# Late head pairs of two self-attentions laid out by DMA through a DRAM scratch, and maxima split on GpSimd

**Profiler page.** How to read it: one execution, slowest core, us unless ns; L and a number is a source line. 1 busy time by engine, 2 the same in 40 slices (tenths; PEclk the granted TensorE clock), 3 DMA queues, 4 the chain that set the end, 5 groups by cost and what they waited for, 6 DMA issues and landing times. The chain is left out here.

```text
span 436.5 us, 6669 instructions; the slowest of 8 cores (433.6 to 436.5 us)
## 1 busy us (share of the span) xinstructions
PE 375.2 (86%) x2312; PEld 213.9 (49%) x2312; DVE 255.6 (59%) x780; ACT 226.0 (52%) x472; POOL 71.7 (16%) x85
## 2 busy tenths in 40 slices
PE   4899999779977979878769999973999999897994
PEld 2454655324563441212124777662446556536794
DVE  5886875246865688986045232435676776255554
ACT  2487889238856244667725434311685676013521
POOL 7000000160034000000028990005000000023001
PEclk9999999899999997999995999995999999999999
DMA  3630000047900000000006000001810000000000
GB/s 60 102 17 1 2 2 2 0 150 151 276 6 1 0 2 1 3 2 3 1 0 194 0 2 0 2 0 36 238 53 1 2 2 0 2 0 2 0 2 12
DMA packets 26267, 14.48 MB, mean 33 GB/s; under 512 B 10925, under 2 KB 24314, under 8 KB 26234
## 3 DMA queue, kind: packets, MB, share of 16 engines
q1 hardware_dynamic: 25802, 13.86, 13.3%
q10 hardware_dynamic: 432, 0.20, 0.2%
HBM read 13.79 MB, written 0.13 MB: 32 GB/s over the span
## 5 line engine op out<-in xcount | busy, mean ns | idle before, releaser
L1374 DVE TENSOR_REDUCE c_NM<-ps_s 128x1 f32<-128x512 f32 x64 | 40.7, 684 | 6.3 <-PE ps_s L1192 6.1
L618 DVE CUSTOM_DVE_ANT_0 a_PR<-ps_s,a_TAB 128x128 f32<-128x128 f32 (+1 forms) x64 | 28.8, 488 | 11.6 <-PE ps_s L476 11.1
L555 ACT ACTIVATE a_PR<-a_PR,a_NM 128x128 f32<-128x128 f32 (+1 forms) x64 | 31.5, 554 | 2.1 <-DVE a_NM L624 2.1
L2287 PEld LDWEIGHTS ps_t<-expert_weights,f_HT 128*128 128x128 f32 x256 | 29.7, 192 | 3.3 <-issue 3.3
L2346 DVE SCALAR_TENSOR_TENSOR X<-ps_t,GATE,X 128x128 f32<-128x128 f32 x32 | 9.0, 344 | 36.9 <-PE ps_t L2287 36.9
L2322 ACT ACTIVATE f_HT<-ps_s,small_L_ffn_b 128x512 f32<-128x512 f32 x26 | 17.9, 689 | 23.5 <-PE ps_s L2261 23.5
L2287 PE MATMUL ps_t<-expert_weights,f_HT 128*128 128x128 f32 x256 | 29.7, 275 | 0.0
L2399 POOL TENSOR_SCALAR BH<-DIST 128x640 f32<-128x640 f32 x16 | 29.2, 1833 | 0.7
L1313 ACT ACTIVATE c_PT<-ps_t 128x512 f32<-128x512 f32 x42 | 23.8, 601 | 7.5 <-PE ps_t L1210 5.5
L2261 PE MATMUL ps_s<-XT,expert_weights 128*128 128x512 f32 x52 | 26.9, 651 | 0.0
L491 PE MATMUL ps_t<-ident,a_PR 128*128 128x128 f32 x160 | 25.4, 282 | 1.3 <-DVE a_PT L609 0.4
(11 more groups left out here) (418 smaller groups left out, 759.6 us busy)
## 6 DMA issues: line engine op xcount, KB each, us to landing
expert_weights<-in_L_ffn_w SPq DMA_DIRECT2D x16, 256.0 KB, 6.3
expert_weights<-in_L_ffn_w SPq DMA_DIRECT2D x24, 128.0 KB, 3.5
small_L_ffn_b<-in_L_ffn_b SPq DMA_DIRECT2D x1, 512.0 KB, 5.9
e_Wk<-in_L_xattn_Wk SPq DMA_DIRECT2D x1, 512.0 KB, 3.9
e_Wv<-in_L_xattn_Wv SPq DMA_DIRECT2D x1, 512.0 KB, 5.0
e_Wq<-in_L_xattn_Wq SPq DMA_DIRECT2D x1, 512.0 KB, 6.8
e_Wo<-in_L_xattn_Wo SPq DMA_DIRECT2D x1, 512.0 KB, 7.5
d_Wq<-in_L_attn_Wq SPq DMA_DIRECT2D x1, 512.0 KB, 4.5
```

Source lines behind the costliest of these rows:

```text
L555: nc.scalar.activation(PR[:, n % (LEAD + 1), qt, 0:k], PR[:, n % (LEAD + 1), qt, 0:k], ACT.Exp, bias=NM[:, n % (LEAD + 1), qt:qt + 1]).the ...
L618: rel.inc(nc.vector.tensor_tensor_reduce(out=PR[:, n % (LEAD + 1), qt, 0:k], in0=c.ps_s[:, qt, 0:k], in1=TAB[:, QT * P - k:], scale=1.0, s ...
L1374: nc.vector.tensor_reduce(NM[:, u % 2, j, qt:qt + 1], MBANKS[m % 3], AX.X, ALU.max, negate=True).then_inc(s_max, 1)
L2287: mm = nc.tensor.matmul(c.ps_t[:, e % 2, q * P:(q + 1) * P], HT[:, e % 2, ch, q * P:(q + 1) * P], w.W2[:, e, ch, :], start=(ch == 0), stop ...
```

**Old kernel.**

| what | value |
|---|---|
| time, median of 2 runs | 441.13 us (438.29 to 443.97) |
| profiled execution | 438.18 us, span 436.5 us on core 4 |
| spans of the 8 cores | 433.6 to 436.5 us |
| busy in the span | PE 375.2 us (86%), DVE 255.6 (59%), ACT 226.0 (52%), POOL 71.7 (16%) |
| tag a, 24 to 28 us: busy of 4 us | PE 3.76, DVE 3.14, ACT 3.32, POOL 0 |
| tag a, 40 to 60 us: busy of 20 us | PE 19.76, DVE 14.66, ACT 17.10 |
| tag c, 160 to 170 us: busy of 10 us | PE 8.13, DVE 8.82, ACT 2.53; granted clock 0.66 |
| tag c, 170 to 180 us: busy of 10 us | PE 7.52, DVE 8.89, ACT 6.36; granted clock 1.00 |
| tag c, 200 to 210 us: busy of 10 us | PE 7.51, DVE 3.60, ACT 7.95 |

**Computes.**

```python
# tag a
scores = jnp.einsum('bhqd,bhkd->bhqk', q, k) * a_k
scores = jnp.where(causal, -jnp.inf, scores)
attn = jax.nn.softmax(scores / np.sqrt(hd), axis=-1)
ctx = jnp.einsum('bhqk,bhkd->bhqd', attn, v)
return ctx @ Wo + bo
...
# tag c
scores = jnp.einsum('bqhd,bkhd->bhqk', q, k) / jnp.sqrt(jnp.float32(dh)).astype(x.dtype)
probs = jax.nn.softmax(scores, axis=-1)
ctx = jnp.einsum('bhqk,bkhd->bqhd', probs, v).reshape(B, T, D)
return ctx @ w_o + b_o
```

**Modification.** In both attentions SyncE stores the three parts of queries and keys to a DRAM scratch (six stores), and then fills pairs 2 and up of QS and KS from it: 28 loads for pairs 2 and 3 and 28 for pairs 4 to 7, each of eight partitions with 1 KB for each pair, and four loads for the last eight rows of the stacks. TensorE waits for a whole set of 28 before the first score that reads it: head 4 and head 8 in tag a, tiles 16 and 32 in tag c. The matmuls and the copies that made these stacks are gone. In tag a the loads of later weights are issued behind all of these. In tag c the split of the maxima runs on GpSimd, and the first group's rows of maxima are issued from ScalarE's queue, the others from SyncE's.

```diff
@@ -40,6 +40,7 @@
 MAXROW = PRODUCTS * HD8
 QUERY_PRODUCTS = (slice(0, 3), slice(3, 6), slice(6, 7))
 KEY_PRODUCTS = (slice(0, 7, 3), slice(1, 7, 3), slice(2, 7, 3))
+LATE_PAIRS = (range(2, 4), range(4, PAIRS))
 NE = 8
 HID0 = 512
...
@@ -162,7 +164,10 @@
                 nc.gpsimd.memset(c.CTT[:, KC:], 0.0)
                 nc.gpsimd.memset(c.neghalf[:, :], -0.5)
                 nc.gpsimd.memset(c.NOUGHT[:, :], 0.0)
+                nc.gpsimd.memset(c.KEYTAIL[:, :], 0.0).then_inc(made, 1)
                 make_line(pool)
+                pool.wait_ge(made, 3)
+                nc.gpsimd.memset(c.KEYTAIL[0:NPART, :], 1.0)
             @block.tensor
             def _(pe):
...
@@ -309,6 +314,47 @@
     return mm
+def lay_rows(sp, kept, w, dst, products, pairs, laid):
+    of = kept.rearrange("w i (u e d) s -> w i e d u s", e=2, d=HD8)
+    pairs = slice(pairs[0], pairs[-1] + 1)
+    for part in range(NPART):
+        for head in range(2):
+            for product in range(PRODUCTS)[products[part]]:
+                r = head * HROWS + product * HD8
+                sp.dma_start(dst[r:r + HD8, pairs, :], of[w, part, head, :, pairs, :]).then_inc(laid, 16)
+def lay_last_rows(sp, dst, src, laid):
+    for head in range(2):
+        sp.dma_start(dst[head * HROWS + MAXROW:(head + 1) * HROWS, 2:, :],
+                     src[0:HROWS - MAXROW, :].rearrange("p (a s) -> p a s", a=1).broadcast_to(
+                         [HROWS - MAXROW, PAIRS - 2, S])).then_inc(laid, 16)
+def lay_stacks(c, sp, kept, QS, KS, PARTS, KEY_TAIL, ready, stored, laid, tails):
+    for part in range(NPART):
+        for w in range(2):
+            ready(part, w)
+            sp.dma_start(kept[w, part], PARTS[:, w, part, :]).then_inc(stored, 16)
+    lay_last_rows(sp, QS, c.NOUGHT, tails)
+    lay_last_rows(sp, KS, KEY_TAIL, tails)
+    sp.wait_ge(stored, 16 * 2 * NPART)
+    for r, pairs in enumerate(LATE_PAIRS):
+        for w, (stack, products) in enumerate(((QS, QUERY_PRODUCTS), (KS, KEY_PRODUCTS))):
+            lay_rows(sp, kept, w, stack, products, pairs, laid[r])
+def wait_stacks(engine, laid, tails, r):
+    engine.wait_ge(laid[r], 16 * 2 * 2 * PRODUCTS)
+    engine.wait_ge(tails, 16 * 4)
 def keep_clock(c, bank, n):
...
@@ -451,21 +511,18 @@
             @block.tensor
             def _(pe):
                 def queries(u):
-                    if u > 1:
-                        pe.wait_ge(s_qout, 2)
-                        pe.wait_ge(s_kout, u)
                     replicate(c, parts[0], c.SELQ, u, stack_bank(FIRST_Q, u)).then_inc(s_q, 1)
                 def stack_keys(u):
-                    if u >= 2:
-                        pe.wait_ge(s_qout, u + 1)
                     replicate(c, parts[1], c.SELK, u, stack_bank(FIRST_K, u)).then_inc(s_k, 1)
                 def score_pair(n, pair):
-                    pe.wait_ge(s_qout, n // 2 + 1)
-                    pe.wait_ge(s_kout, n // 2 + 1)
+                    if n < 4:
+                        pe.wait_ge(s_qout, n // 2 + 1)
+                        pe.wait_ge(s_kout, n // 2 + 1)
+                    elif pair == 0 and n in (4, 8):
+                        wait_stacks(pe, laid, s_tails, n // 4 - 1)
                     if n:
                         pe.wait_ge(maxed, 2 * (n - 1) + pair + 1)
                     for qt in (2 * pair, 2 * pair + 1):
...
@@ -527,12 +584,8 @@
                     for pair in range(2):
                         if n + LEAD < H:
                             score_pair(n + LEAD, pair)
-                        if pair and n + 2 < PAIRS:
-                            stack_keys(n + 2)
                         turn(n, 2 * pair)
                         turn(n, 2 * pair + 1)
-                        if pair == 0 and n + 2 < PAIRS:
-                            queries(n + 2)
                     if j == 0 and t >= 2:
                         group_end_pe(c, pe, t - 2, s_ct, s_ctx, s_ftr, CT4)
                     if j < 3 and t:
...
@@ -1135,25 +1181,41 @@
             return dict(zip(order[1:], order))
         user_before = shared_uses()
+        laid = (s_laid1, s_laid2)
+        def lay_maxima(queue, t):
+            for e in range(2):
+                r, rows = HROWS * e + MAXROW, NPART * TILES // 2
+                queue.dma_start(QS[r:r + NPART, 2 * t:2 * t + 2, :].rearrange("a w (k q) -> a w k q", q=P),
+                                NMT[e * rows:(e + 1) * rows, t % 2, :]).then_inc(s_row, 16)
         def shared_bank_free(pe, use):
             if use in user_before:
                 kind, n = user_before[use]
-                emptied = {"q": s_qout, "k": s_kout, "n": s_nm, "t": s_ctx}[kind]
+                emptied = {"n": s_nm, "t": s_ctx}[kind]
                 pe.wait_ge(emptied, n + 1)
         with nc.Block() as block:
             @block.sync
             def _(sp):
+                def ready(part, w):
+                    if part < 2:
+                        sp.wait_ge(s_part, 2 * part + w + 1)
+                    else:
+                        sp.wait_ge(s_less, 2 + w + 1)
+                lay_stacks(c, sp, kept, QS, KS, PARTS, c.KEYTAIL, ready, s_stored, laid, s_tails)
                 operands.lay_parts(sp)
-                for t in range(GROUPS):
+                sp.wait_ge(s_tails, 16 * 4)
+                for t in range(1, GROUPS):
                     sp.wait_ge(s_nm, t + 1)
-                    for e in range(2):
-                        r, rows = HROWS * e + MAXROW, NPART * TILES // 2
-                        sp.dma_start(QS[r:r + NPART, 2 * t:2 * t + 2, :].rearrange("a w (k q) -> a w k q", q=P),
-                                     NMT[e * rows:(e + 1) * rows, t % 2, :]).then_inc(s_row, 16)
+                    lay_maxima(sp, t)
                 sp.wait_ge(s_row, rows_all * GROUPS)
+                for r in range(2):
+                    wait_stacks(sp, laid, s_tails, r)
                 operands.wait_parts(sp)
             @block.gpsimd
...
@@ -1164,6 +1226,21 @@
                 nc.gpsimd.tensor_tensor(
                     XB[:, :, :], c.X[:, :, :],
                     weights.BO[:, :].rearrange("p (a d) -> p a d", a=1).broadcast_to([P, QT, P]), ALU.add).then_inc(s_xb, 1)
+                msplit = Chain(s_msplit)
+                for u in range(GROUPS):
+                    nm = NM[:, u % 2, :, :]
+                    pool.wait_ge(s_max, TILES * (u + 1))
+                    if u >= 2:
+                        pool.wait_ge(s_nt, u - 1)
+                    for i in range(NPART):
+                        msplit.inc(nc.gpsimd.tensor_copy(NMB[:, i, :, :], nm))
+                        msplit.wait(pool)
+                        msplit.inc(nc.gpsimd.tensor_copy(NMS[:, u % 2, :, i, :, :],
+                                                         NMB[:, i, :, :].rearrange("p (w e) q -> p e w q", e=2)))
+                        if i < NPART - 1:
+                            msplit.inc(nc.gpsimd.tensor_tensor(nm, nm, NMB[:, i, :, :], ALU.subtract))
+                            msplit.wait(pool)
                 pool.wait_ge(s_tile, QT)
                 nc.gpsimd.tensor_tensor(c.X[:, :, :], c.X[:, :, :], XB[:, :, :], ALU.add).then_inc(s_inner, 1)
                 norm_scales(c, pool, QT, RS, s_stats, s_rstd)
...
@@ -1171,22 +1248,20 @@
             @block.tensor
             def _(pe):
                 def queries(u):
-                    if u >= 2:
-                        shared_bank_free(pe, ("q", u))
-                    replicate(c, parts[0], c.SELQ, u, FIRST_Q[u] if u < 2 else c.ps_f[:, :]).then_inc(s_q, 1)
+                    replicate(c, parts[0], c.SELQ, u, FIRST_Q[u]).then_inc(s_q, 1)
                 def keys(u):
-                    if u >= 2:
-                        shared_bank_free(pe, ("k", u))
-                    replicate(c, parts[1], c.SELK, u, FIRST_K[u] if u < 2 else c.ps_f[:, :]).then_inc(s_k, 1)
+                    replicate(c, parts[1], c.SELK, u, FIRST_K[u]).then_inc(s_k, 1)
                 def score(m):
                     u, i = divmod(m, TILES)
                     qt, j = divmod(i, GH)
-                    if i < GH:
-                        pe.wait_ge(s_qout, 2 * u + j // 2 + 1)
-                        pe.wait_ge(s_kout, 2 * u + j // 2 + 1)
+                    if u == 0 and i < GH:
+                        pe.wait_ge(s_qout, j // 2 + 1)
+                        pe.wait_ge(s_kout, j // 2 + 1)
+                    elif u in (1, 2) and i == 0:
+                        wait_stacks(pe, laid, s_tails, u - 1)
                     if m >= 3:
                         pe.wait_ge(s_max, m - 2)
                     nc.tensor.matmul(MBANKS[m % 3], QS[head_rows(j), 2 * u + j // 2, qt * P:(qt + 1) * P],
...
@@ -1282,10 +1353,6 @@
                     score_by_key(m)
                     if i % GH == GH - 1 and m >= TILES // 2 - 1:
                         value_products(m // GH - 1)
-                    if i in (0, 3) and t + 2 < GROUPS:
-                        queries(2 * t + 4 + i // 3)
```

(58 more changed lines are left out.)

**After the run.** Run time stayed within half a per cent, down by 0.49%.

The changed kernel takes 436.57 us (median of 37 runs) against 438.36 us (36 runs) of the kernel before on the same chips: the ratio is 0.9951, 95% interval 0.9935 to 0.9967. So it is faster by 0.5%, about 2 us, where 434 us, about 7 us less than 441, was forecast (441.13 us was the median of only two runs of the kernel before).

What follows compares the result with a forecast made beforehand. The prediction took TensorE to pace tag a where the change acts, with SyncE's serial load issues taking much of the gain back. From 441 us it subtracted 1 for tag a and 6 for tag c: 434 us, between 425 and 446.

Steps and rivals of the forecast that it cites:

- Tag a's sum: In tag a, six heads without stacks give back about 6 us; a load stall of about 5 us leaves 1 us gain.
- Tag c's sum: In tag c, loads land just in time; lead some 3 us shorter less one, loop keeps 4: gain about 6 us.
- All cores taken as one: For loads in both attentions, one SyncE issue cost was used, 0.34 to 0.44 us plus a gap near 0.04.
- The split on GpSimd: In tag c, slower split takes back one us of the lead; VectorE loses copies and splits, about 7 us, 4 kept.
- The strongest way to a slower kernel: Loads cost SyncE about 0.8 us each; waits in both attentions stall TensorE 10 us and more each; about 470 us.

**Why the prediction was wrong in size.**

The forecast was a gain of 7 us, to 434 us; the measured gain is 0.5% (interval 0.3 to 0.65%), about 2 us. The direction held and 436.6 us lies in the range of 425 to 446, but the gain is less than a third of the sum. The time comes nearer than the gain does, since 441 was the median of two runs: 36 runs of the kernel before give 438.4 us, from which the same sum makes 431.

**The main cause.** The stacks that TensorE no longer makes are laid by 28 loads for each set, issued one behind the other on SyncE's queue, and on the odd cores TensorE stands and waits for them: 4.8 to 7.4 us at head 4 of tag a and 6.6 to 7.2 us in tag c. With pairs 2 and 3 made by TensorE as before, and only pairs 4 to 7 laid by loads, these waits are gone and the kernel takes 427.3 us, ratio 0.9714: a gain of 2.9%, more than the forecast. With six more loads ahead of the first set, 3 us of issues in each attention, it takes 442.6 us. The gain did not fail to exist; it was spent in a new wait for the issue of loads.

**Tag a's sum (a wait of 5 us at head 4, then head 8 near 42 us, a gain of 1 us): missed on the odd cores.** On core 0, with loads issued at 0.34 us, tag a did end 1.3 us sooner than before. The wait was 4.8 us on core 1, but that it came near 5 is luck: the loads were in place at 32.3 us and not at 30, and TensorE came 2 us late, at 27.6 us, when its clock had been 0.57 from 20 to 24 us. On cores 3, 5 and 7 the wait was 5.9 to 7.4 us. I took 3.1 us for each head behind it. Measured on core 1: 4.2 us for heads 4 and 5, with the clock at 0.50 from 32 to 40 us, behind a stretch in which TensorE was idle (at a clock of 1.00, with pairs 2 and 3 made by TensorE, it was 2.7 us). Head 8 began at 47.85 us, 2.7 us later than before on that core.

The Trainium skill, "TensorE: Matmul & The Clock Gate", part 1, says that the throttled clock is the default and that activity releases it; the trace agrees behind the wait, 0.50 after the idle stretch and 1.00 where matmuls of zeros filled it; the 0.57 ahead of the wait came while TensorE was busy 3.74 of 4 us, and what set it stays open. The clock, however, is the smaller part of the loss. With 30 matmuls of zeros ahead of head 4 (and 19 and 10 ahead of tiles 16 and 32) it stayed at 1.00 on core 1 through the wait and heads 4 to 7. Then a wait of 1.78 us came up at head 8, tag a ended at 92.22 against 92.15 us on core 1 and 1.2 to 1.3 us sooner on cores 3 and 7, and the kernel took 435.9 us, not distinguishable from 436.6.

The second set of 28 loads is issued at 45.6 us on core 1, not by the 40 us that a landing at 42 us needs. That is the term that was mis-sized, the time to issue a set of 28 loads: I gave 28 issues 11 to 13 us and started them at about 16 us; on core 1 they took 13.7 us, began at 17.24, behind 3 us of issues for the last rows of the stacks that I had left out, and the second 28 took 14.7 us. With tag c alone changed, the kernel takes 434.3 us (ratio 0.9857), and the odd cores end tag a 1.8 us sooner on the mean (2.4 us on core 1): its change costs them that where I had counted a gain of 1.

**Tag c's sum (loads just in time, a gain of 6 us): missed for the odd cores.** I had the first 28 loads land 17 us and the second 30 us after the parts were ready; on core 1 tile 16 could start only after 19.8 us and tile 32 after 33.0 us, having waited 4.33 and 2.47 us. The stage shortened by 4.1 us there, and by 9.5 us on core 0, where nothing waits for the loads. The lead (the part ahead of the scores by key) reached its first split earlier, by 3.4 us against the 3 of the forecast, and on core 1 the wait took nearly all of it back: from the last parts to the first score by key it is 26.9 us, before 27.2. On core 0 the lead gained 2.3 us, where 3 less 1 was forecast, and the main loop behind it 7.2 us, where 4 was: with the loads in time tag c gives more than the sum said.

**All cores taken as one: missed.** I read the issue of loads from one core, 0.34 to 0.44 us. The trace of the kernel before already had the difference: the load that I read at 0.34 us took 0.46 to 0.48 us on all four odd cores. Core 1:

```profile
9.26 0.48 SPq L673 DMA_DIRECT2D b_BK<-in_L_xattn_bk  x1
```

In the changed kernel the loads from the scratch cost 0.34 us each on core 0 and 0.46 us on core 1, so the even cores ended at 423.4 to 429.2 us and the odd ones at 432.5 to 434.1 us. The time is that of the slowest.

**The split on GpSimd (slower by a microsecond, VectorE freed, part of the 4 us kept in the loop): not borne out.** The eight operations take 1.8 us on GpSimd and 1.4 us on VectorE, from the start of the first to the end of the last, so the loss was half a microsecond. With the split back on VectorE the kernel took 435.0 us (ratio 0.9887, interval 0.9793 to 0.9981), so the move gave no gain that can be seen. On core 0 the loop behind the first score by key took 57.7 us with the split on VectorE and 57.8 us without it: freeing VectorE of the splits gave nothing back, and tag c's gain comes from the rest of its change. That is the stacks, and the first group's rows of maxima issued from ScalarE's queue, which no run took apart.

**The strongest way to a slower kernel (0.8 us an issue, waits of 10 us and more): did not come.** It was the right mechanism at 0.46 us an issue.

**What to carry to other kernels.**

When work moves from a busy engine to loads, count the issues of every set on its one queue, ahead of them whatever else the queue holds, and set the moment of the last landing against the moment of first use, for each first use. Where the first set can't arrive in time, leave its work on the engine and load only what is used later: here half of the loads gave 2.9%, all of them 0.5%. And read every core, for the slowest core after a change can be one on which the same work is slower than on the core that the page showed.

The Trainium skill, "DMA: Bandwidth & Descriptors", section "Issuing engines are not separate DMA queues", says that the sequencer's time to initiate a DMA is usually small relative to the DMA itself. For these loads of 16 KB the measurement differs: on core 1 the 28 of the first set took 13.7 us to issue, at least 0.46 us each, and TensorE went on 1.4 us after the last of them was issued.

**What the runs showed of the hardware.**

- The same loads from the DRAM scratch take longer to issue on the odd cores than on the even ones, in every kernel that has them. In the changed kernel the first 14 of KS in tag a take 6.48 to 6.50 us on cores 1, 3, 5 and 7 (0.46 us each) and 4.74 or 4.75 us on the others (0.34 us); other fourteens of it took up to 8.1 us on core 1. It is not a matter of the scratch alone: the load of b_BK, a bias for a later stage, takes 0.33 or 0.34 us on core 0 and 0.46 to 0.48 us on core 1, in the kernel before too, while the load of e_Wk takes the same on both, 0.33 to 0.36 us. What sets it stays open.
- TensorE's clock at 0.50 also held from 24 to 28 us on core 4 of the changed kernel, and was 0.57 from 20 to 24 us on core 1, ahead of any wait for a load, while TensorE was busy 3.74 of 4 us there. On core 0 it was 1.00 in the same stretch. In the kernel before, and with pairs 2 and 3 made by TensorE, none of the 8 cores showed it from 16 to 52 us. What set it there was not found.
- The new wait at head 8 of the kernel with 30 matmuls of zeros ahead of head 4 brought its own slow stretch on core 1 (granted clock 0.64 from 48 to 52 us): seven transposes took 1.76 us at 48.3 us, and 0.96 us at 42.9 us.
